# Query stacks of the first two rounds on ScalarE's queue, and a later wait for the rows of maxima

**Trace summary.** The page is one execution under the profiler, slowest core; times in us unless marked ns, Lnnn a source line. Parts: engine busy times, 40 slices in busy tenths (PEclk is TensorE's granted clock), DMA queues, the critical chain, the costliest instruction groups (busy, mean ns, idle before and its releaser), DMA issues.

```text
span 959.7 us, 12655 instructions
## 1 busy us (share of the span) xinstructions
PE 910.2 (95%) x4129; PEld 538.2 (56%) x4129; DVE 629.1 (66%) x1277; ACT 416.7 (43%) x789; POOL 104.7 (11%) x108
## 2 busy tenths in 40 slices
PE   8998899999999989999899999999999998999988
PEld 4756445446757545544876644554676754555445
DVE  6767888864735688883662688886473568888231
ACT  3012277672321256766221237677231135777520
POOL 5311000000321000000420100000032100000000
PEclk9999999999999999999999999999999999999999
DMA  7301687502200587802020269850220057870020
GB/s 242 75 1 30 101 109 94 89 2 88 88 1 1 100 105 107 110 25 89 14 78 1 48 96 114 99 90 3 88 88 0 1 97 98 116 88 3 2 88 22
DMA packets 45472, 64.62 MB, mean 67 GB/s; under 512 B 9910, under 2 KB 33884, under 8 KB 45148
## 3 DMA queue, kind: packets, MB, share of 16 engines
q1 hardware_dynamic: 43800, 63.22, 37.4%
q10 hardware_dynamic: 1412, 0.53, 0.2%
q0 software_dynamic: 192, 0.01, 0.0%
HBM read 25.40 MB, written 2.10 MB: 29 GB/s over the span
## 4 chain that ended last, share of the span: by engine, by line
PE 73%; DVE 10%; DMA 6%; issue 5%; ACT 4%; SPq 2%; POOL 0%; DVEq 0%; ACTq 0%
PE PS L1106 33%; PE PS L1340 11%; PE PS L1300 10%; PE PS L1316 9%; DMA QS<-max_rows 4%; DVE neg_max L980 4%; PE PS L1412 3%; SPq L443 2%; ACT PROB L733 2%; DMA KS<-k_parts 1%; PE PS L1393 1%; PE PS L1154 1%; PE PS L1196 1%; PE PS L1193 1%; PE PS L1194 1%
## 5 line engine op out<-in xcount | busy, mean ns | idle before, releaser
L980 DVE TENSOR_REDUCE neg_max<-PS 128x1 f32<-128x512 f32 x512 | 321.4, 680 | 49.6 <-PE PS L1300 46.4
L733 ACT ACTIVATE PROB<-PS 128x512 f32<-128x512 f32 x512 | 272.2, 601 | 112.2 <-PE PS L1316 111.1
L1300 PE MATMUL PS<-KS,QS 96*128 96x512 f32 x384 | 175.5, 473 | 8.0 <-DMA KS<-k_parts 4.4
L1316 PE MATMUL PS<-QS,KS 98*128 98x512 f32 x384 | 151.8, 402 | 0.8 <-ACT PROB L733 0.8
L1340 PE MATMUL PS<-PROB,V 128*17 128x512 f32 x1024 | 133.9, 598 | 6.2 <-DMA QS<-max_rows 5.4
L1300 PEld LDWEIGHTS PS<-KS,QS 96*128 96x128 f32 x384 | 71.7, 188 | 105.2 <-DVE neg_max L980 80.0
L535 POOL TENSOR_TENSOR rstd<-var_eps,minus_half 128x2 f32<-128x2 f32 (+1 forms) x40 | 32.1, 803 | 661.8 <-DVE var_eps L810 661.8
L1316 PEld LDWEIGHTS PS<-QS,KS 98*128 98x128 f32 x384 | 72.2, 190 | 18.0 <-ACT PROB L733 8.8
L628 ACT ACTIVATE geluT<-PS 128x512 f32<-128x512 f32 x32 | 19.1, 597 | 104.8 <-PE PS L1106 104.8
L1106 PE MATMUL PS<-actT,W 128*128 128x512 f32 x128 | 56.0, 595 | 1.1 <-ACT actT L665 1.1
L1106 PE MATMUL PS<-W,hT 128*128 128x256 f32 x256 | 56.0, 379 | 0.9 <-DVE hT L923 0.9
(11 more groups left out here) (165 smaller groups left out, 1192.4 us busy)
## 6 DMA issues: line engine op xcount, KB each, us to landing
W<-in_L_xattn_w SPq DMA_DIRECT2D x8, 1024.0 KB, 7.5
QS<-q_parts SPq DMA_DIRECT2D x64, 128.0 KB, 4.6
KS<-k_parts SPq DMA_DIRECT2D x64, 128.0 KB, 4.7
QS<-q_parts SPq DMA_DIRECT2D x64, 64.0 KB, 2.3
KS<-k_parts SPq DMA_DIRECT2D x64, 64.0 KB, 2.3
QS_lent<-q_parts SPq DMA_DIRECT2D x32, 128.0 KB, 4.9
KS_lent<-k_parts SPq DMA_DIRECT2D x32, 128.0 KB, 4.9
x_in<-in_x SPq DMA_DIRECT2D x4, 512.0 KB, 3.5
```

Of the source, the lines that this page charges most:

```text
L733: act.activation(PROB[:, blk % 2, s % NJ, half, :], PS[:, SCORE_BANK + u % SCORE_BANKS, :], ACT.Exp, scale=KD ** -0.5).then_inc(exped.sem, 1)
L980: nc.vector.tensor_reduce(neg_max[:, g % 2, c:c + 1], PS[:, n % MAX_BANKS, :], AX.X, ALU.max, negate=True).then_inc(max_red.sem, 1)
L1300: pe.matmul(PS[:, n % MAX_BANKS, :], QS[slot][0:ROW_MAX, j, t * P:(t + 1) * P], KS[slot][0:ROW_MAX, j, :], start=True, stop=True).then_inc ...
L1316: pe.matmul(PS[:, SCORE_BANK + u % SCORE_BANKS, :], KS[slot][0:ROWS, j, st * P:(st + 1) * P], QS[slot][0:ROWS, j, :], start=True, stop=Tru ...
```

**Timings so far.**

| what | value |
|---|---|
| time, median of 3 runs (lowest, highest) | 962.84 us (960.22, 964.96) |
| the profiled execution: its time, its span | 961.44 us, 959.7 us |
| TensorE matmul busy | 910.2 us, 95% of the span |
| VectorE busy | 629.1 us, 66% |
| ScalarE busy | 416.7 us, 43% |
| chain that ended last | TensorE 73%, VectorE 10%, DMA 6%, issue 5%, ScalarE 4%, SyncE's queue 2% |
| query stack of one tile, 64 KB, from issue to landing | 2.3 us (median) |
| key stack of one tile, 64 KB, from issue to landing | 2.3 us (median) |

**Computes.**

```python
# B, S, D, H, M, KD = 4, 512, 256, 16, 2, 16   (M = 2 attention modules, 32 heads in all)
n1 = _ln(x, ln1_g, ln1_b)
mha_probs = softmax(mean(n1, axis=1) @ mha_rw + mha_rb)
q  = einsum('btd,mdhk->mbhtk', n1, mha_wq) + mha_bq[:, None, :, None, :]
kk = einsum('btd,mdhk->mbhtk', n1, mha_wk) + mha_bk[:, None, :, None, :]
v  = einsum('btd,mdhk->mbhtk', n1, mha_wv) + mha_bv[:, None, :, None, :]
scores = einsum('mbhtk,mbhsk->mbhts', q, kk) / sqrt(KD)
attn = softmax(scores, axis=-1)
ctx = einsum('mbhts,mbhsk->mbthk', attn, v)
mha_out = einsum('mbthk,mhkd->mbtd', ctx, mha_wo) + mha_bo[:, None, None, :]
x = x + einsum('mbtd,bm->btd', mha_out, mha_probs)
# then a second layer norm, the top 2 of 8 experts with gelu, and the residual
```

**Modification.** For rounds 0 and 1, SyncE sends only the key stacks. ScalarE sends the query stacks, two DMAs for each tile, in this order: tile 0 of round 0 after the fourth high part, tile 1 after the sixth, tile 2 after the eighth, then tile 0 of round 1, tile 3 of round 0 and tiles 1 to 3 of round 1, and only then its first copy of values. From round 2 on SyncE sends both. At the first step of each round TensorE now does the value product and both matmuls for the maxima, then waits for the rows of maxima, then does both scores; before, the wait stood ahead of all of them and the two kinds of score alternated.

```diff
+        def stack_queries(eng, r, tiles):
+
+            g = KD * group(tiles.start, r)
+            n = (KD, 2, (tiles.stop - tiles.start) * T)
+            for block in range(2):
+                src = q_parts[g:g + KD, block, tiles, :].rearrange("p (a j) t -> p a (j t)", a=1).broadcast_to(n)
+                at0 = ROW_PARTS + 2 * KD * block
+                dst = QS[r % RING][at0:at0 + 2 * KD, tiles, :].rearrange("p j t -> p (j t)")
+                eng.dma_start(dst.bitcast(F32), src.bitcast(F32)).then_inc(stacked[r % RING][tiles.stop - 1].sem, 16)
+
+        def stack_keys(eng, r, tiles):
...
@@ SyncE
-                    stack_tiles(0, slice(j, j + 1))
+                    stack_keys(sp, 0, slice(j, j + 1))
                     if j == 2:
-                        stack_tiles(1, slice(0, 1))
+                        stack_keys(sp, 1, slice(0, 1))
                 for j in range(1, NJ):
-                    stack_tiles(1, slice(j, j + 1))
+                    stack_keys(sp, 1, slice(j, j + 1))
...
-                        stack_tiles(r, tiles)
+                        stack_queries(sp, r, tiles)
+                        stack_keys(sp, r, tiles)
@@ ScalarE
+                def send_queries(r, j):
+                    act.wait_ge(qk_lo.sem, qk_lo.at(b, 2 * j + 1))
+                    stack_queries(act, r, slice(j, j + 1))
+
                 for n in range(2 * NJ):
                     high_part(n)
+                    if n >= 3 and n % 2:
+                        send_queries(0, (n - 3) // 2)
+                send_queries(1, 0)
+                send_queries(0, NJ - 1)
+                for j in range(1, NJ):
+                    send_queries(1, j)
                 for t in range(2):
                     copy_values(t)
@@ TensorE
-                    if 0 <= s < STEPS and s % PER_ROUND == 0:
-                        pe.wait_ge(max_stacked[r % 2].sem, max_stacked[r % 2].at(b, 16 * (r // 2 + 1)))
                     if s >= 2 and s % 2 == 0:
                         value_product((s - 2) // NJ - 1, (s - 2) % NJ // 2)
+                    opens = 0 <= s < STEPS and s % PER_ROUND == 0
+                    if opens:
+                        for half in range(2):
+                            if m < STEPS:
+                                score_for_max(m, half)
+                        pe.wait_ge(max_stacked[r % 2].sem, max_stacked[r % 2].at(b, 16 * (r // 2 + 1)))
                     for half in range(2):
-                        if m < STEPS:
+                        if m < STEPS and not opens:
                             score_for_max(m, half)
                         if 0 <= s < STEPS:
                             score(s, half)
```

More of the change, by code:

```diff
@@ L379, in shifted @@
             return [(dst, src) for dst, src in ((slice(n, P), slice(0, P - n)), (slice(0, n), slice(P - n, P))) if dst.stop > dst.start]
+        def stack_queries(eng, r, tiles):
[7 more added lines that the diff above has]
+        def stack_keys(eng, r, tiles):
+            g = KD * group(tiles.start, r)
+            src = k_parts[g:g + KD, :, tiles, :].rearrange("p a j t -> p a (j t)")
+            for block in range(2):
+                at0 = ROW_PARTS + 2 * KD * block
+                dst = KS[r % RING][at0:at0 + 2 * KD, tiles, :].rearrange("p j t -> p (j t)")
+                eng.dma_start(dst.bitcast(F32), src.bitcast(F32)).then_inc(stacked[r % RING][tiles.stop - 1].sem, 16)
         def col(name, i):
@@ L431, in stack_rounds @@
                     sp.dma_start(dst[0:ROW_PARTS, :, :].bitcast(F32), QS_own[0:ROW_PARTS, 0, :, :].bitcast(F32)).then_inc(lent_made.sem, 16)
[L433 to L443, removed]
                 for j in range(NJ):
```

**Outcome.** Change in run time: +0.57%.

| what | before | changed |
|---|---|---|
| time, median of 15 runs (lowest, highest) | 964.96 us (959.4, 967.61) | 969.74 us (966.49, 972.72) |
| ratio of the changed kernel to the one before, 95% interval | | 1.0057 (1.0039 to 1.0074) |
| the profiled execution's span | 959.7 us | 968.7 us |
| mean granted clock of TensorE in it | 0.998 | 0.989 |

The changed kernel is slower by about 5 us; the interval leaves out 1 and lies far inside 2%. The waits of the kernel after, whole span (engine and line that waited, what it waited for, total us, times, longest us), with the lines that answer to the earlier trace rows. L1307 is now the value projection, L702 the copy of values, L1318 `score_for_max`, L1334 `score`, L1358 `value_product`, L998 VectorE's maximum, L389 the issue of a query stack.

A forecast was written before the change was run, and what follows sets the result against it. The prediction took TensorE, 95% busy, to bound the kernel. From 962.8 us it took off 6 us for the later wait and added 8 us for the split of the queues: 965 us, range 956 to 974 us.

The forecast's parts named there:

- The gain of the later wait: At value_product in the rounds: nearly all 5.4 us of waits for the rows of maxima goes, 6 us gained.
- Where the queue loses: At the third value projection: the copy of values comes behind twelve issues on ScalarE, so TensorE stalls by about 2.2 us.
- How much it loses: ScalarE's query stack issues, about 0.64 us each: 2 us lost for each of four sequences, 8 us in all.
- The strongest way to the other side: In the lead, the 2 us stall hides behind queued maxima, stack waits vanish: 954 us; chance of faster 0.22.

**Why the prediction was right on the whole, and where it was off.**

The forecast was 965 us, a change within half a per cent, as 6 us gained by the later wait and 8 us lost by ScalarE's queue. Measured was 969.74 us, slower by 0.57% (0.39% to 0.74%): inside the range of 956 to 974 us, in the direction of the sum, but just beyond the bound of half a per cent. The net loss is about 5 us where the sum had 2 us.

**The main cause** of the slower kernel is the order of ScalarE's program. Twelve DMA issues for query stacks, 8.73 us of them, stand ahead of the copy of values that frees a PSUM bank for the third value projection, so TensorE waits 2.4 to 3.4 us in each sequence (11.2 us in all). With the queue part alone the kernel took 973.74 us against 963.41 us of the kernel before. With the same issues in the same engine, but the two copies put between them, the whole change took 962.12 us against 963.41 us; with a small exponential moved ahead of the last four issues too, 955.4 us against 962.19 us.

**The gain of the later wait: right.** The forecast took the 5.4 us of waits for the rows of maxima and some weight loads as gone, 6 us. With that part alone the kernel was 0.62% faster (0.34% to 0.90%), 958.19 us against 963.41 us. In every kernel with the later wait the stretches from the first score of a sequence to its last took 393 us in sum where they had taken 401 us, and the stretches ahead of the first score gave about 2.3 us back, as the first score now comes behind both matmuls for the maxima.

**Where the queue loses: right, with some luck in the number.** The forecast named the third value projection, waiting for the first copy of values behind six tiles of sends, with 2.2 us in each sequence. In the second sequence, which it was worked out for, the trace has 2.45 us. Three errors nearly cancel in it. The forecast had the first query stack 0.8 us late; it was 0.2 to 0.3 us late, since ScalarE's issue began beside the high part written ahead of it and not behind its end, and the last high part still came 7.8 us behind the fourth, as before. The copy was to start 7.6 us after the last high part; it started 8.16 us after it. And TensorE reached the bank about 0.4 us earlier than forecast, as a wait for a stack ahead of it had gone.

**How much it loses: too small.** The term was 2 us for each sequence, 8 us in all; measured with the queue part alone was 1.14%, about 11 us. The term that was too small is the time of the issues. The forecast had 7.6 us for twelve; in the changed kernel they took 9.32, 8.73, 8.70 and 10.23 us in the four sequences, and TensorE stood 2.98, 2.45, 2.39 and 3.39 us behind them. With the queue part alone the stall was 10.6 us in sum, where the forecast had 8.8 us. Most single issues took 0.6 us, as forecast, and a few from 0.85 to 1.90 us. In the second sequence these were the last two, about when SyncE began to issue the 128 KB stacks of round 2. What makes them slow stays open, but two engines that issue at once are not enough for it: ten of the twelve took 0.58 to 0.62 us beside SyncE's. On the other side, the wait for stacks fell from 4.4 us to 2.7 us. That leaves a net stall of 8.9 us, near the forecast. The rest of the 11 us is not traced in full; the lower clock, told below, is one candidate, as the median granted clock with the queue part alone was 0.991, against 0.996 for the kernel before.

A 64 KB query stack took 2.8 us from issue to landing instead of 2.3 us. The Trainium skill, "DMA: Bandwidth & Descriptors", section "Issuing engines are not separate DMA queues", says that DMAs issued by several engines run on the same 16 DMA engines and interleave, so that only issuing time is saved, and calls that usually small beside the DMA itself. The trace agrees: the landing got longer, and one issue of 0.6 us is small beside 2.8 us. What cost time was twelve of them in front of work on which TensorE waits.

**The clock: missed.** The forecast took the stall as time in which TensorE stands, and nothing more. In the profiled execution the granted clock fell during the stall in the first sequence, to 0.78 in one stretch of 5 us and 0.53 in the next, in the third to 0.86 and 0.79, and in the fourth to 0.73 and 0.58; in the second it stayed at 1.00. In the first sequence it had also been 0.74 from 100 to 105 us, behind the wait for the first stack. The kernel before had 1.00 at all these places. The Trainium skill, "TensorE: Matmul & The Clock Gate", section "What's actually happening", lists two states of the clock, 1.2 GHz after idleness and 2.4 GHz after activity. The trace agrees: a pair of value matmuls took 1.02 us ahead of the stall and 2.08 us behind it. With 1.9 us of matmuls on ones put into the stall the clock stayed at 1.00 there and the ratio was 1.0035 instead of 1.0057, about 2 us, though the intervals overlap (1.0014 to 1.0056, and 1.0039 to 1.0074). The runs of one kernel give a larger estimate: 0.001 of mean granted clock went with 0.7 to 1.2 us, and the changed kernel's median clock was 0.989 against 0.996 of the kernel before, which makes 5 to 8 us. That is a correlation, as a longer stall lengthens a run by itself too. The size is not settled; on the larger estimate the clock goes with the whole net loss.

**The strongest way to the other side** was that VectorE's queued maxima would hide the stall, with 954 us. They didn't: VectorE had two of them left at the stall and then stood 2.49 us itself. The kernel came down to 955.4 us only when the order of ScalarE's program was changed so that the stall went away.

**What no forecast term had** was the small exponential that stands behind the last sends. It cost nothing in the changed kernel, where the stall came first. With the copies put between the sends, VectorE waited 5.9 us in four for it, and TensorE up to 2.12 us for VectorE.

**What to carry to other kernels.**

A DMA issue costs the issuing engine its time in program order (here mostly 0.6 us each, up to 1.9 us), so a compute engine should take issues only in places where nobody waits for what comes next in its program: with the same sixteen issues in each sequence the kernel was at 1.0057 or at 0.9913 of the time before, by their order alone. When issues move to another queue, list everything behind them in that engine's program, and who waits for each item: here a copy that frees a bank and a tiny exponential, the second hidden until the first was mended. A wait placed directly ahead of its first user, behind independent work, is a plain gain where the engine is the bottleneck, as the 0.62% of the later wait shows. Where a stall of the bottleneck engine is counted, look at the granted clock behind it too.

**What the runs showed of the hardware that was not expected.**

Two engines that issue DMAs at the same time need not slow each other: ten issues on ScalarE took 0.58 to 0.62 us each beside SyncE's of the same size (64 KB). Others were slower: 0.95 and 1.33 us on ScalarE when SyncE's 128 KB stacks began, 1.90 us once among 64 KB stacks, and 1.2 to 1.3 us on SyncE in the kernel before, where ScalarE issued no stack at all. Why is not shown. An issue on ScalarE began beside the activation written ahead of it (both at 333.53 us, the activation 0.69 us long).

A stall of TensorE of about 3 us was followed in some sequences by matmuls at half the clock (a pair of value matmuls at 2.08 us instead of 1.02 us), in others not: the second sequence stood 2.45 us with the clock at 1.00 throughout. Keeping TensorE busy in a stall has to be measured for length first: five matmuls on ones took 4.46 us and made the stop longer (972.14 us), two took 1.88 us, kept the clock and cost no time (966.18 us, where the kernel without them took 969.74 us).
